# Row maxima of an attention kernel brought to their rows by a block transpose on VectorE and four transfers

**Profile.** The page is one execution under the profiler, slowest core; times in us unless marked ns, Lnnn a source line. Parts: engine busy times, 40 slices in busy tenths (PEclk is TensorE's granted clock), DMA queues, the critical chain, the costliest instruction groups (busy, mean ns, idle before and its releaser), DMA issues.

```text
span 147.8 us, 2995 instructions; the slowest of 8 cores (146.8 to 147.8 us)
## 1 busy us (share of the span) xinstructions
PE 138.7 (94%) x1056; PEld 76.8 (52%) x1056; DVE 107.3 (73%) x180; ACT 106.3 (72%) x208; POOL 49.5 (34%) x83
## 2 busy tenths in 40 slices
PE   4989999999999999999999999999999999799991
PEld 4979996555543334334334344334334352278790
DVE  0973538986999998998998998998996226436501
ACT  4169447699798897897897797897897778751250
POOL 7939991895873541241011011011011003202300
PEclk9999999999999999999999999999999999999999
DMA  5930000122232122231221210000000000000011
GB/s 145 223 114 0 4 11 4 36 52 57 78 89 75 52 57 63 75 89 41 69 77 38 72 44 2 7 0 2 2 0 7 2 0 2 0 4 2 0 71 71
DMA packets 4407, 6.41 MB, mean 43 GB/s; under 512 B 1096, under 2 KB 1704, under 8 KB 4392
## 3 DMA queue, kind: packets, MB, share of 16 engines
q1 hardware_dynamic: 4392, 6.22, 16.3%
HBM read 1.78 MB, written 0.52 MB: 16 GB/s over the span
## 4 chain that ended last, share of the span: by engine, by line
PE 79%; ACT 10%; DVE 4%; issue 3%; POOL 1%; ACTq 0%; DVEq 0%; POOLq 0%
PE shared L862 22%; PE st_bank L843 17%; PE s_pair L812 9%; PE st_bank L711 6%; PE shared L740 5%; ACT probs L479 4%; PE s_pair L872 3%; PE st_bank L717 3%; ACT o_sb L494 2%; PE shared L711 2%; PE s_pair L684 2%; PE st_bank L676 1%; PE s_pair L689 1%; DVE stats L522 1%; PE st_bank L832 1%
## 5 line engine op out<-in xcount | busy, mean ns | idle before, releaser
L619 DVE TENSOR_REDUCE row_max<-s_pair 128x2 f32<-128x1024 f32 x64 | 77.0, 1224 | 7.3 <-PE s_pair L812 6.0
L479 ACT ACTIVATE probs<-st_bank 128x512 f32<-128x512 f32 x122 | 66.0, 599 | 12.3 <-PE st_bank L843 8.5
L843 PE MATMUL st_bank<-q_rows,k_rows 64*128 64x512 f32 x122 | 45.2, 453 | 0.4 <-ACT probs L479 0.3
L812 PE MATMUL s_pair<-k_rows,q_rows 64*128 64x512 f32 x128 | 43.6, 453 | 0.2 <-DVE k_rows L565 0.2
L862 PE MATMUL shared<-probs,v_aug 128*32 128x256 f32 (+1 forms) x456 | 39.4, 417 | 0.1
L843 PEld LDWEIGHTS st_bank<-q_rows,k_rows 64*128 64x128 f32 x122 | 18.6, 184 | 24.2 <-ACT probs L479 14.2
L361 POOL CAST m_stage<-row_max 128x8 fp32r<-128x8 f32 x16 | 3.0, 189 | 58.8 <-DVE row_max L619 58.8
L812 PEld LDWEIGHTS s_pair<-k_rows,q_rows 64*128 64x128 f32 x128 | 17.3, 184 | 3.1 <-issue 1.3
L862 PEld LDWEIGHTS shared<-probs,v_aug 128*32 128x32 f32 x456 | 9.0, 107 | 18.0 <-ACT probs L479 11.6
L402 ACT ACTIVATE h<-s_pair,const 128x512 f32<-128x512 f32 x16 | 9.8, 690 | 6.3 <-PE s_pair L689 4.0
L300 POOL TENSOR_TENSOR rstd<-var_eps,minus_half 128x4 f32<-128x4 f32 x6 | 6.2, 1041 | 20.4 <-DVE var_eps L532 20.3
(11 more groups left out here) (120 smaller groups left out, 150.6 us busy)
## 6 DMA issues: line engine op xcount, KB each, us to landing
q_rows<-q_parts SPq DMA_DIRECT2D x28, 64.0 KB, 2.0
k_rows<-k_parts SPq DMA_DIRECT2D x28, 64.0 KB, 2.0
const<-in_consts SPq DMA_DIRECT2D x1, 640.0 KB, 7.4
res<-in_x SPq DMA_DIRECT2D x2, 256.0 KB, 2.9
h<-in_w SPq DMA_DIRECT2D x2, 256.0 KB, 5.2
out<-res SPq DMA_DIRECT2D x2, 256.0 KB, 2.1
q_rows<-m_turned SPq DMA_DIRECT2D x16, 8.0 KB
const<-in_consts SPq DMA_DIRECT2D x1, 72.0 KB, 5.2
```

Of the source, the lines that this page charges most:

```text
L479: e.activation(probs[:, v % PROB_SLOTS, kt, s, :], ring_bank(n)[:, :], ACT.Exp, scale=SCALE)\
L619: e.tensor_reduce(row_max[:, v % 2, :, t], score_bank(n)[:, :, :], AX.X, ALU.max).then_inc(s_used, 1)
L812: i = e.matmul(score_bank(n)[:, s, :], q_rows[rows, g, hh, t * P:(t + 1) * P], k_rows[rows, g, hh, :], start=True, stop=True)
L843: e.matmul(ring_bank(n)[:, :], k_rows[rows, g, hh, kt * P:(kt + 1) * P], q_rows[rows, g, hh, :], start=True, stop=True).then_inc(bank_fill ...
```

**Old kernel.**

- time, median of 3: 149.64 us (149.63 to 149.78)
- the profiled execution: 149.54 us, its span 147.8 us
- cores: 146.8 to 147.8 us, granted TensorE clock 0.996 to 1.0
- PE / DVE / ACT / POOL busy: 138.7 / 107.3 / 106.3 / 49.5 us
- in 40 to 60 us: PE / DVE / ACT / POOL: 19.85 / 19.03 / 17.64 / 9.63 us of 20
- in 80 to 100 us: 19.73 / 18.62 / 17.20 / 1.56 us of 20
- reciprocal and scaling of a group, VectorE (L626, L628): 0.25 and 0.29 us
- smallest operation of VectorE, var_eps of 128x4 (L532): 0.16 us; A's attention norm: 18.08 to 18.24 us
- clear of q_rows ahead of A's deviation, Pool (L311): 2.67 us, from 16.23 us
- row maxima, VectorE: 64 reductions of 1224 ns
- transposes of maxima, TensorE: 15 of 277 ns, and one in the drain
- copies of maxima, ScalarE: 15 of 251 ns; one of 280 ns on VectorE
- transfers of maxima: 16, all issued by SP, the first at 36.46 us

**Computes.**

```python
def ffn(x):      # ternary weights, exact gelu
    h = gelu(einsum('bsd,fd->bsf', x, ternary(W1)) + b1)
    return einsum('bsf,df->bsd', h, ternary(W2)) + b2

def attn(x):
    q, k, v = (proj(w, b) for w, b in ((wq, bq), (wk, bk), (wv, bv)))   # b h l d
    scores = einsum('bhqd,bhkd->bhqk', q, k) / sqrt(16)
    out = einsum('bhqk,bhkd->bhqd', softmax(scores), v)
    return einsum('bld,ed->ble', heads_joined(out), wo) + bo

x = x + 0.5 * ffn(layernorm(x))
x = x + attn(layernorm(x))
x = x + 0.5 * ffn(layernorm(x))
```

**Change tried.** VectorE turns the 32 columns of m_stage in 32x32 blocks, one instruction for a pair, issued after the reduction of the first unit of the next pair. The maxima then lie in four blocks of partitions, and four transfers bring them to q_rows: two by SP, and two by Pool, which issues them after the rest of its work of that pair. TensorE's transposes, their places in the ring and ScalarE's copies are gone. One clear of q_rows on Pool stands behind the reciprocal deviation of A's attention norm instead of ahead of it.

```diff
--- before.py
+++ after.py
@@ -18,7 +18,7 @@
 PARTS = 2
 TERMS = PARTS * PARTS
 ST_BANKS = 3
-TURN = 6
+FLIP = 4
 PROB_SLOTS = 3
 LEAD = 9
 CENTRED = 4
@@ -47,7 +47,8 @@
     LAST_PAIR = GROUPS * PAIRS - 1
     A, B = 0, 1
     ROWS_IN = 16 * 2 * TERMS
-    M_IN = 16
+    BLOCK = 32
+    M_IN = 16 * (P // BLOCK)
     OF_GROUP = 2 * PAIRS * DH
 
     with ExitStack() as ctx:
@@ -115,8 +116,8 @@
         q_rows, k_rows = (sb(n, [P, GROUPS, PAIRS, L], F32R) for n in ("q_rows", "k_rows"))
         v_aug = sb("v_aug", [P, NB, T, HEADS, VW])
         row_max = sb("row_max", [P, 2, 2, T])
-        m_stage = sb("m_stage", [P, 2, 2 * PARTS * T], F32R)
-        m_turned = sb("m_turned", [2 * PARTS * T, 2, P])
+        m_stage = sb("m_stage", [P, 2, BLOCK], F32R)
+        m_turned = sb("m_turned", [P, 2, BLOCK])
         probs = sb("probs", [P, PROB_SLOTS, T, 2, L])
         o_sb = sb("o_sb", [P, L])
         inv_sum = sb("inv_sum", [P, T, GROUP])
@@ -162,11 +163,11 @@
         k_rows_high, q_rows_high = sem("k_rows_high"), sem("q_rows_high")
         q_rows_full = sem("q_rows_full")
         k_first, q_first = sem("k_first"), sems("q_first", PAIRS)
-        rows_in, m_in = sems("rows_in", GROUPS), sems("m_in", GROUPS * PAIRS)
+        rows_in, m_in = sems("rows_in", GROUPS), sems("m_in", 2)
+        m_by_pool = sems("m_by_pool", GROUPS * PAIRS)
         rows_clear = sems("rows_clear", NB)
         s_ps, s_used = sem("s_ps"), sem("s_used")
-        last_max_turned, last_max_out = sem("last_max_turned"), sem("last_max_out")
-        m_high, m_low = sem("m_high"), sem("m_low")
+        m_high, m_low, m_flipped = sem("m_high"), sem("m_low"), sem("m_flipped")
         bank_filled, bank_used, pv_done = sem("bank_filled"), sem("bank_used"), sem("pv_done")
         o_out_done, o_turned, inv_ready, o_scaled_done = sem("o_out"), sem("o_turned"), sem("inv_ready"), sem("o_scaled")
         stored = sem("stored")
@@ -183,14 +184,10 @@
             g, rest = divmod(k - LEAD - TURN_O, UNITS_OF_GROUP)
             return g if g >= 0 and rest == 0 else None
 
-        ring, place = [], {}
-        for k in range(UNITS + LEAD):
-            v, ago = divmod(k - TURN, UNITS_OF_PAIR)
-            largest = [("max", v)] if ago == 0 and 0 <= v < LAST_PAIR else []
-            scores = [("scores", k - LEAD, s) for s in range(2)] if k >= LEAD else []
-            ring += largest + scores if turned_at(k) is None else scores + largest
-        for n, what in enumerate(ring):
-            place[what] = n
+        ring = [(u, s) for u in range(UNITS) for s in range(2)]
+
+        def place(u, s):
+            return 2 * u + s
 
         taken, score_place = [], {}
         for k in range(UNITS):
@@ -203,7 +200,7 @@
         def score_bank(n):
             return s_pair[n % 2]
 
-        drain = place["scores", UNITS - LEAD, 0]
+        drain = place(UNITS - LEAD, 0)
         drain_banks = [st_bank[(drain + n) % ST_BANKS] for n in range(ST_BANKS)] + [s_pair[1][:, s, :] for s in range(2)]
 
         def ring_bank(n):
@@ -214,6 +211,15 @@
 
         ALL, EARLY, LATE = slice(0, L), slice(0, P), slice(P, L)
         HALF = slice(0, L // 2), slice(L // 2, L)
+
+        def wait_max(e, v):
+            e.wait_ge(m_in[v % 2], M_IN // 2 * (v // 2 + 1))
+            e.wait_ge(m_by_pool[v], M_IN // 2)
+
+        def max_transfer(e, v, n, landed):
+            g, hh = divmod(v, PAIRS)
+            to = q_rows[MAX_ROWS, g, hh, :].bitcast(F32).rearrange("r (j n i) -> r j n i", j=T, i=BLOCK)
+            e.dma_start(to[:, :, n, :], m_turned[n * BLOCK:n * BLOCK + 2 * PARTS * T, v % 2, :]).then_inc(landed, 16)
 
         block = ctx.enter_context(nc.Block())
 
@@ -245,13 +251,9 @@
                             .broadcast_to([2 * PARTS, (groups.stop - groups.start) * PAIRS * T, P])).then_inc(fill_in[b], 16)
 
             def load_max(v):
-                g, hh = divmod(v, PAIRS)
-                if v < LAST_PAIR:
-                    e.wait_ge(bank_used, place["max", v] + 1)
-                else:
-                    e.wait_ge(last_max_out, 1)
-                e.dma_start(q_rows[MAX_ROWS, g, hh, :].bitcast(F32).rearrange("r (j l) -> r j l", l=P),
-                            m_turned[:, v % 2, :]).then_inc(m_in[v], 16)
+                e.wait_ge(m_flipped, v + 1)
+                for n in range(2):
+                    max_transfer(e, v, n, m_in[v % 2])
 
             load_x(A)
             load_x(B)
@@ -340,8 +342,8 @@
             e.wait_ge(b2_halved, 1)
             add_row(A, b2_half[:, :], first)
             add_row(B, b2_half[:, :], first)
+            inverse_std(A, att)
             clear_rows(A, q_rows, slice(1, NG))
-            inverse_std(A, att)
             for g in range(NG, GROUPS - 1):
                 clear_rows(B, k_rows, slice(g, g + 1))
             inverse_std(B, att)
@@ -356,8 +358,8 @@
 
                 e.wait_ge(s_used, score_place["unit", UNITS_OF_PAIR * (v + 1) - 1] + 1)
                 if v >= 2:
-                    e.wait_ge(bank_filled, place["max", v - 2] + 1)
-                stage = m_stage[:, v % 2, :].rearrange("p (s t j) -> p s t j", s=2, t=PARTS)
+                    e.wait_ge(m_flipped, v - 1)
+                stage = m_stage[:, v % 2, 0:2 * PARTS * T].rearrange("p (s t j) -> p s t j", s=2, t=PARTS)
                 e.tensor_copy(stage[:, :, 0, :], row_max[:, v % 2, :, :]).then_inc(m_high, 1)
                 e.wait_ge(m_high, v + 1)
                 e.tensor_tensor(stage[:, :, 1, :], row_max[:, v % 2, :, :], stage[:, :, 0, :], ALU.subtract)\
@@ -385,6 +387,9 @@
                     add_row(A, bo_r, att)
                 elif v == 6:
                     add_row(B, bo_r, att)
+                e.wait_ge(m_flipped, v + 1)
+                for n in range(2, P // BLOCK):
+                    max_transfer(e, v, n, m_by_pool[v])
             inverse_std(A, second)
             add_row(A, b2_half[:, :], second)
             inverse_std(B, second)
@@ -479,13 +484,6 @@
                 e.activation(probs[:, v % PROB_SLOTS, kt, s, :], ring_bank(n)[:, :], ACT.Exp, scale=SCALE)\
                     .then_inc(bank_used, 1)
 
-            def max_out(n, v):
-
-                if v >= 2:
-                    e.wait_ge(m_in[v - 2], M_IN)
-                e.wait_ge(bank_filled, n + 1)
-                e.activation(m_turned[:, v % 2, :], ring_bank(n)[0:2 * PARTS * T, 0:P], ACT.Copy).then_inc(bank_used, 1)
-
             def o_out(g):
 
                 e.wait_ge(pv_done, T * (g + 1))
@@ -493,15 +491,10 @@
                     e.wait_ge(o_turned, g)
                 e.activation(o_sb[:, :], shared[:, :], ACT.Copy).then_inc(o_out_done, 1)
 
-            for n, what in enumerate(ring):
-                if what[0] == "max":
-                    max_out(n, what[1])
-                    if what[1] == 0:
-                        parts_high(B, att[B].k_ps, k_parts, bk_c, att[B].k_hi, st_bank[1])
-                        whole_out(B, 1, st_bank[1])
-                        whole_out(B, 2, shared)
-                    continue
-                _, u, s = what
+            parts_high(B, att[B].k_ps, k_parts, bk_c, att[B].k_hi, st_bank[1])
+            whole_out(B, 1, st_bank[1])
+            whole_out(B, 2, shared)
+            for n, (u, s) in enumerate(ring):
                 exponential(n, u, s)
                 g, rest = divmod(u - O_OUT, UNITS_OF_GROUP)
                 if s == 1 and rest == 0 and 0 <= g < GROUPS - 2:
@@ -618,6 +611,13 @@
                 e.wait_ge(s_ps, u + 1)
                 e.tensor_reduce(row_max[:, v % 2, :, t], score_bank(n)[:, :, :], AX.X, ALU.max).then_inc(s_used, 1)
 
+            def flip_max(v):
+
+                e.wait_ge(m_low, v + 1)
+                if v >= 2:
+                    wait_max(e, v - 2)
+                e.transpose(m_turned[:, v % 2, :], m_stage[:, v % 2, :].bitcast(F32)).then_inc(m_flipped, 1)
+
             def scale(g, bank):
 
                 b, c = divmod(g, NG)
@@ -644,14 +644,15 @@
             for n, (kind, index) in enumerate(taken):
                 if kind == "unit":
                     reduce_scores(index)
+                    v, after = divmod(index - FLIP, UNITS_OF_PAIR)
+                    if v >= 0 and after == 0:
+                        flip_max(v)
                     if index == 1:
                         centre_of(B, att, centre_ready[1])
                         rows_out(0, 1, ALL, k_rows_high, 3, st_bank[2], bk_rows, k_rows, k_first)
                 else:
                     scale(index, score_bank(n)[:, 0, :])
-            e.wait_ge(last_max_turned, 1)
-            e.wait_ge(m_in[LAST_PAIR - 2], M_IN)
-            e.tensor_copy(m_turned[:, LAST_PAIR % 2, :], s_pair[0][0:2 * PARTS * T, 1, 0:P]).then_inc(last_max_out, 1)
+            flip_max(LAST_PAIR)
             attn_out(A, s_pair[0][:, 0, :])
             att_residual(A, s_pair[0][:, 1, :])
             normalise(A, second, att[A].done, T)
@@ -824,20 +825,12 @@
                 else:
```

(24 more changed lines are left out.)

**Forecast.** The prediction took VectorE to pace the kernel from 40 to 112 us. Moved clear -0.4, late start +1.8, steady part +0.8 and end -0.4 summed to +1.8 us against 149.63, hence 151.4 us, range 149.8 to 153.5.

**After the run.** The edit cost 2.2% of the run time.

| | before | after |
|---|---|---|
| time, median of 4 | 149.63 us | 153.31 us (152.25 to 156.07) |
| ratio of the times | | 1.022, 95% interval 1.017 to 1.027 |
| the profiled execution, its span | 149.54, 147.8 us | 152.25, 150.2 us |
| granted TensorE clock by core | 0.996 to 1.0 | 0.964 to 0.977 |

What follows compares the result with a forecast made beforehand.

Steps and rivals of the forecast that it cites:

- four terms: Moved clear -0.4, late start +1.8, steady part +0.8, end of the kernel -0.4 us: sum +1.8 us.
- The late start: At the start, Pool sends half the first maxima behind its first pair's work: shifted scores 1.2 to 2.4 us late, say 1.8.
- The steady part: From 40 to 112 us, VectorE's flips add 1.8 us and removed waits save about 1: about 0.8 us lost.
- the choice of the pacer: From 40 to 112 us three engines run close together and VectorE paces, with one reduction of 1.24 us a unit.
- The moved clear: Before the scores, VectorE no longer waits for the reciprocal deviation behind a 2.67 us clear: 0.4 of 0.6 us gained.
- The end of the kernel: The drain loses a transpose and a copy: 0.4 us gained.
- nothing later wins the late start back: After the start, VectorE runs dry behind TensorE's blocked queue, and nothing later has room to recover the 1.8 us.
- The rival in which slow Pool transfers stall every second pair: Pool transfers slower than SP's would stall every second pair and lead beyond 153 us; no separate chance given.

**Why the prediction was half right.**

The forecast was 151.4 us, slower, by four terms; measured were 153.31 us. The direction and the main place were right, two terms were wrong, one in sign, and one cost was not in the sum at all.

- **The cause of the slowdown.** Pool issues its half of the maxima behind its other work of the pair. In the first pair this work waits for ScalarE and ends at 37.2 us, so the first shifted scores go out at 39.82 us and TensorE is idle for 1.86 us; its clock then falls to half for some 10 us. With nothing changed but Pool's order (maxima first in every pair, two clears made one) the kernel took 148.3 us, 0.993 times the kernel before (0.989 to 0.996), instead of 1.022 times. That is the main cause, shown by this run.
- **The late start, right.** It was put at 1.8 us, from where Pool's work ends and a landing of 2 us. From the first reduction of scores to the first exponential it took 14.73 us instead of 13.04: 1.7 us. The first pair's two transfers by Pool landed in 2.0 and 1.8 us.
- **The clock, missed.** No term stood for it. From the first exponential to the first reciprocal of the head outputs the cores took 18.2 to 19.9 us instead of 17.0, 1.4 us more at the median and 2.6 on the slowest. With matmuls of constants run in the wait, which did not get shorter, some cores kept their clock. Those ended at 147.85 us, near the 147.5 of the kernel before, and those with a mean clock below 0.98 at 150.5 (medians): 2.6 us for the fall. This is what the sum lacked. In the changed kernel TensorE did 0.18 us of work in 2 us, and then its clock read 0.5 instead of 1.0. By the Trainium skill, "TensorE: Matmul & The Clock Gate", section "Part 1: The HAM clock gate", the array's clock is set by how busy TensorE has recently been. This fall agrees with it. The falls in the last section here, on cores that read fully busy, do not, and there the measurement stands.
- **The steady part, wrong in sign.** The prediction called VectorE the pacer, since its reductions are nearly back to back, and charged it 1.8 us for the flips against a 1 us gain: 0.8 us slower. It became 1.2 us faster, 10.83 us a group instead of 11.10. The step that failed is the first one, the choice of the pacer. A unit takes TensorE 1.233 us by the spacing of its scores, and VectorE 1.22. With every flip done twice the pitch stayed at 10.82 to 10.84 us; with a 0.28 us transpose put back on TensorE in every second pair it rose to 11.02 to 11.05. The flip was mis-sized as well, 0.20 us long and 0.13 us in the queue, but hides at any of these sizes. A small wait of VectorE for TensorE in each group was the sign: the engine that others wait for is the pacer.
- **The moved clear, over-sized.** Pool now gives VectorE the reciprocal deviation of A's attention norm ahead of a clear. Of 0.6 us, 0.4 was counted; from A's attention norm (var_eps) to the first reduction it took 7.81 us instead of 7.96, so 0.15. VectorE's wait for the deviation fell from 1.68 to 1.15 us, but TensorE was in B's feed-forward until 20.54 us and only then took up what VectorE had begun to write at 19.08: the wait was mostly beside the path.
- **The end of the kernel**, which lost a transpose and a copy: 0.4 counted, 0.2 measured.
- **That nothing later wins the late start back**, right: after the first reciprocal the five groups took 54.2 to 54.5 us and the end 35.9 to 36.1 on all eight cores, whatever came before.
- **The rival in which slow Pool transfers stall every second pair** did not come true: Pool's transfers landed in 1.7 us at the median, and the groups took 10.81 to 10.89 us, but for one of the five with up to 11.11. Single ones were slow, though: up to 3.7 us, and one of 2.9 to 3.3 us near 85 us on all eight cores. Nor was it better to leave Pool out: with all four transfers on SP the kernel took 153.66 us, as nine issues take 5.54 us and a pair only 5.42. The Trainium skill, "Trainium Kernel Development and Optimization", Key Constraints, says that issuing from several engines saves only the issue time of the sequencer. Here that issue time is what ran short on SP alone.

Against the kernel before, the slowest core lost 1.7 us to the wait and 2.6 us from the first exponential to the first reciprocal, to the clock and the second pair's wait, and gained 1.2 us in the groups, 0.2 at the end and 0.15 ahead of the scores; it also reached A's attention norm 0.3 us earlier. That makes 2.4 us, the difference of the spans (150.2 and 147.8).

What stays open: how much of the 2.6 us on the slowest core of the changed kernel is the clock and how much the second pair's maxima, which came 0.56 us late as well. The two were not separated there; but the five cores with a mean clock of 0.977 took 18.2 to 18.5 us for this stretch and the three with 0.964 to 0.966 took 19.3 to 19.9. It also stays open why single transfers by Pool take over 3 us, and why the clock falls on one core and not on the next.

**What to carry to other kernels.**

- A transfer issued from a compute engine waits for all that stands ahead of it in that engine's order. Put it right behind what releases it, above all in the first rounds, in which that engine still does set-up work.
- Price a new wait of TensorE twice: once for its length, and once for the clock that may fall after it. Here the 1.9 us of idleness cost 1.7 us as a wait, and the stretch behind it, with the clock at half, 1.4 us more at the median of the cores and 2.6 on the slowest.
- When two engines look full, find the pacer by spacing, not by busy share: who waits for whom once per round. Work moved from the pacer to the other one can be free: here VectorE read 93% busy before (18.62 of 20 us) and took on one flip of 0.2 us a pair, or two, without a longer group.

**What was not expected of the hardware.**

The clock also fell on cores whose TensorE reads fully busy just before. With Pool's transfers of the first two pairs moved ahead of its other work, core 0 shows it (window in us, its length, busy time and number of instructions of TensorE, its weight loads, VectorE, ScalarE and Pool, then granted clock, DMA share, GB/s):

```profile
38.00:40.00 2.00, 2.00 (x11) 0.99 (x11) 2.00 (x4) 1.99 (x5) 0.99 (x3) 1.00 0.26 66
40.00:42.00 2.00, 2.00 (x9) 0.97 (x8) 2.00 (x2) 2.00 (x6) 1.98 (x3) 1.00 0.20 45
42.00:44.00 2.00, 1.94 (x8) 1.08 (x7) 1.29 (x2) 1.83 (x5) 1.92 (x5) 0.64 0.43 110
44.00:46.00 2.00, 2.00 (x13) 0.70 (x12) 1.91 (x3) 0.87 (x2) 2.00 (x3) 0.50 0.06 14
```

It fell between 42 and 44 us after 4 us of 2.00 in 2.00. Core 3 of the same execution had 1.95, 1.74 and 1.59 us in the windows from 40 to 46 us and kept 1.0. In this stretch the windows hold only 8 to 13 matmuls, where the steady part has 24; the kernel before has 9 to 11 from 38 to 44 us and kept its clock. The busy time and the number in such rows alone therefore do not decide, and which cores fall differs from one execution to the next. Why was not settled. Among the things that differ are single slow transfers: on core 1 of the same execution one took 3.7 us to land, and the clock fell after TensorE had been idle for 2.16 us. The spread shows it: ten executions of that kernel lie between 149.6 and 152.7 us, where those of the kernel before lie between 149.45 and 150.38 us.

Pool's transfers of 2 KB land in 1.7 us at the median, but the longest took 3.7 us in the changed kernel and 3.8 us with Pool's transfers first in every pair, where it held TensorE of the slowest core for 1.1 us.

A flip of a 128x32 float32 tile takes 0.20 us on VectorE, 0.13 us of its queue, as the next reduction overlaps its end.
